# Weights handed over transposed, W3·W4 folded in two halves, and the first row blocks of W3 and W4 loaded as fp32 and cast on chip

**Profile.** One profiled execution on the slowest core, in us unless ns is written; L12 is line 12 of the kernel. 1 busy time (PEld: TensorE's weight loads), 2 busy tenths in 40 slices (PEclk: granted clock), 3 DMA queues, 4 the chain that ended last, 5 costly groups with the idle time before them and its releaser, 6 DMA issues.

```text
span 1234.5 us, 16974 instructions; the slowest of 8 cores (1229.9 to 1234.5 us)
## 1 busy us (share of the span) xinstructions
PE 1215.0 (98%) x5822; PEld 557.9 (45%) x5822; DVE 701.2 (57%) x1239; ACT 273.4 (22%) x499; POOL 177.8 (14%) x125
## 2 busy tenths in 40 slices
PE   7999999999999999999999999999999999999998
PEld 4454444444444444444444444444444444444443
DVE  4458460878787775454544545455454554645553
ACT  3453333122122221121111211212112112121120
POOL 2332124666662100000000000000000000000000
PEclk9999999999999999999999999999999999999999
DMA  9899674476664544242442424424254342533433
GB/s 137 201 245 232 148 149 139 165 218 220 215 225 144 146 93 112 43 120 61 111 111 61 120 53 118 111 60 120 44 128 99 73 119 44 128 83 88 112 81 90
DMA packets 202324, 153.21 MB, mean 124 GB/s; under 512 B 170984, under 2 KB 173056, under 8 KB 201216
## 3 DMA queue, kind: packets, MB, share of 16 engines
q1 hardware_dynamic: 195424, 135.32, 43.3%
q0 software_dynamic: 5456, 8.39, 4.6%
q10 hardware_dynamic: 1360, 8.41, 1.9%
HBM read 76.60 MB, written 41.94 MB: 96 GB/s over the span
## 4 chain that ended last, share of the span: by engine, by line
PE 91%; DMA 4%; DVE 4%; issue 1%; POOL 0%; SPq 0%; ACT 0%; DVEq 0%; POOLq 0%; ACTq 0%
PE ring L1109 36%; PE po L1156 18%; PE pf L1156 13%; PE pf L927 4%; PE po L927 4%; PE ring L945 4%; PE ring L1036 2%; DMA y<-x 2%; DVE T L580 1%; PE po L1064 1%; PE pf L1070 1%; DMA T<-x 1%; PE po L1057 1%; PE po L997 1%; PE pf L945 1%; DMA V<-W 1%
## 5 line engine op out<-in xcount | busy, mean ns | idle before, releaser
L1109 PE MATMUL ring<-XT,gq 128*128 128x512 bf16 x2048 | 452.5, 379 | 0.0
L632 DVE TENSOR_REDUCE mx<-ring 128x1 f32<-128x512 f32 x256 | 176.2, 690 | 239.6 <-PE ring L1109 239.4
L1109 PEld LDWEIGHTS ring<-XT,gq 128*128 128x128 bf16 x2048 | 200.4, 98 | 241.6
L892 ACT ACTIVATE Et<-ring,ngm 128x1024 bf16<-128x1024 f32 x128 | 141.5, 1110 | 629.6 <-DVE ngm L645 618.7
L1156 PE MATMUL po<-T,PT 128*128 128x512 bf16 x512 | 119.7, 383 | 2.1 <-DVE PT L681 2.1
L1156 PE MATMUL pf<-V,PT 128*128 128x512 bf16 x512 | 115.7, 379 | 0.0
L1156 PE MATMUL po<-V,PT 128*128 128x512 bf16 x512 | 115.6, 379 | 0.0
L945 PE MATMUL ring<-XT,T 128*128 128x512 bf16 x448 | 101.4, 379 | 0.0
L1156 PEld LDWEIGHTS po<-T,PT 128*128 128x128 bf16 x512 | 50.5, 99 | 64.0 <-issue 4.7
L1156 PEld LDWEIGHTS po<-V,PT 128*128 128x128 bf16 x512 | 50.1, 98 | 60.4
L1156 PEld LDWEIGHTS pf<-V,PT 128*128 128x128 bf16 x512 | 50.1, 98 | 60.4
(11 more groups left out here) (129 smaller groups left out, 1008.6 us busy)
## 6 DMA issues: line engine op xcount, KB each, us to landing
T<-x SPq DMA_DIRECT2D x30, 512.0 KB, 5.4
y<-y_scratch SPq DMA_DIRECT2D x30, 512.0 KB, 4.6
out<-y SPq DMA_DIRECT2D x30, 512.0 KB, 3.8
y<-x SPq DMA_DIRECT2D x26, 512.0 KB, 5.3
y_scratch<-y SPq DMA_DIRECT2D x18, 512.0 KB, 3.8
gq<-q_scratch SPq DMA_DIRECT2D x32, 256.0 KB, 3.1
q_scratch<-PT ACTq DMA_DIRECT2D x7, 1024.0 KB, 7.9
y_scratch<-T SPq DMA_DIRECT2D x14, 512.0 KB, 3.5
```

What stands on the lines that cost most here:

```text
L632: e.reduce_max(mx8[:, b:b + 1], bank[b % 4], axis=AX.X).then_inc(s_smx, 1)
L892: e.activation(Et[:, a:a + 1024], ring[:, 1024 * v:1024 * (v + 1)], AF.Exp, bias=ngm[:, h:h + 1], scale=SCALE, accum_out=r4[:, t % 2, 2 * ...
L1109: mm = e.matmul(bank[b], gq[:, t % 2, c, :], XT[:, c, tb * 512:(tb + 1) * 512], start=(c == 0), stop=(c == 7))
```

**Old kernel.**

| | before |
|---|---|
| median of 3 runs | 1236.04 us |
| profiled execution: its time / span of its slowest core | 1236.01 / 1234.5 us |
| TensorE matmul busy | 1215.0 us, 98% |
| VectorE / ScalarE / GpSimd busy | 57% / 22% / 14% |
| TensorE in 0 to 10 us / 10 to 20 / 20 to 50 | 1.30 / 9.48 / 30.00 us busy |
| granted TensorE clock | 9 of 9 tenths in all slices |

**Reference program.**

```python
xn = layernorm(x)                                  # x: (8, 4096, 1024) fp32
Q, K, V = xn @ W1 + b1, xn @ W2 + b2, xn @ W3 + b3 # W: 1024 x 1024
attn = softmax(Q @ K.T / 32)
a = (attn @ V) @ W4 + b4
# ffn: W_real, W_imag (512 x 512) unfolded from the small tensors G1, G2
real = x_re @ W_real.T - x_im @ W_imag.T + bias_real
imag = x_re @ W_imag.T + x_im @ W_real.T + bias_imag
out = x + a + concat(real, imag)                                   # x_re, x_im: halves of the columns of xn
```

**Modification.** The host hands over W1, W2 and W3 transposed, the biases as columns and G1, G2 already spread. The transposes of W3, W2 (TensorE) and W1 (DMA) fall away. W3·W4 is done in two parts, first row blocks 0 to 3, then 4 to 7, for all 8 × 2 output tiles: ScalarE copies the first part to SBUF in fp32, VectorE adds the second. The two products with a replicated bias row (b3·W4 and u) become 64 matmuls with one column each. Row block 0 of W3 and of W4 comes as fp32 from SyncE's queue; ScalarE and VectorE cast it.

```diff
 def sync_program(e):
-        e.wait_ge(d_w4b, 16)
+        e.dma_start(w30, w3_d[rows(0), :]).then_inc(d_w30, 16)
+        e.dma_start(w40, w4_d[rows(0), :]).then_inc(d_w40, 16)
         for k in range(4):
+            e.wait_ge(d_w34[5 if k < 2 else 7], 32)
             e.dma_start(xg[k], x_d[rows(k), :]).then_inc(d_xg[k], 16)
...
-            if k in (11, 13, 15, 17):
...
-                    e.dma_start_transpose(W1T[:, :, rows(m)], W1raw[:, m, :]
 def gpsimd_program(e):
+        for j in range(1, 8):
+            load_rows(W3T, w3_d, j, 1, d_w34[j])
+            load_rows(W4raw, w4_d, j, 1, d_w34[j])
...
 def vector_program(e):
-        for n in range(4):
-            weight_op(n)
...
+        def add_w34(m, h):
+            e.wait_ge(s_w34m, 16 + 8 * h + m + 1)
+            if m == 0:
+                e.wait_ge(s_w34p, 8 * h + 8)
+            e.tensor_add(W34[:, m, 512 * h:512 * (h + 1)], part[h][:, m, :], fbank[m]
+                         ).then_inc(s_w34e, 1)
+        e.wait_ge(d_w40, 16)
+        e.tensor_copy(W4raw[:, 0, :], w40).then_inc(s_w40, 1)
...
+        for m in range(8):
+            add_w34(m, 0)
         stats(0)
         stats(1)
+        add_w34(0, 1)
         shift(0)
+        add_w34(1, 1)
+        shift(1)
+        for m in range(2, 6):
+            add_w34(m, 1)
+        evict_group(("xn", 0))
+        add_w34(6, 1)
+        add_w34(7, 1)
         stats(2)
-        shift(1)
-        evict_group(("xn", 0))
         shift(2)
         stats(3)
...
 def scalar_program(e):
+        def keep_w34(m, h):
+            e.wait_ge(s_w34m, 8 * h + m + 1)
+            e.activation(part[h][:, m, :], fbank[m], AF.Identity).then_inc(s_w34p, 1)
+        e.wait_ge(d_w30, 16)
+        e.activation(W3T[:, 0, :], w30, AF.Identity).then_inc(s_w30, 1)
+        for h in range(2):
+            for m in range(8):
+                keep_w34(m, h)
 def tensor_program(e):
+        def fold34(q, h):
+            def mac(m, j):
+                return e.matmul(fbank[m], W3T[:, j, rows(m)], W4half[h][:, j, :],
+                                start=(j == 4 * q), stop=(j == 4 * q + 3))
+            def free(m):
+                n = 16 * q + 8 * h + m
+                if 8 <= n < 24:
+                    e.wait_ge(s_w34p, n - 7)
+                elif n >= 24:
+                    e.wait_ge(s_w34e, n - 23)
+            for j in (4 * q, 4 * q + 1):
+                if h == 0:
+                    if j == 0:
+                        e.wait_ge(s_w30, 1)
+                        e.wait_ge(s_w40, 1)
+                    else:
+                        e.wait_ge(d_w34[j], 32)
+                    for m in range(8):
+                        if j == 4 * q:
+                            free(m)
+                        mac(m, j)
+            if h == 0:
+                e.wait_ge(d_w34[4 * q + 2], 32)
+                e.wait_ge(d_w34[4 * q + 3], 32)
+            for m in range(8):
+                if h == 1:
+                    free(m)
+                    mac(m, 4 * q)
+                    mac(m, 4 * q + 1)
+                mac(m, 4 * q + 2)
+                mac(m, 4 * q + 3).then_inc(s_w34m, 1)
+        fold34(0, 0)
+        fold34(0, 1)
+        fold34(1, 0)
+        fold34(1, 1)
         turn(("xn", 0))
         turn(("xn", 1))
...
-        def u_row():
...
+        def u_col():
+            for m in range(8):
                 for j in range(8):
-                    mm = e.matmul(bank[2 + h], b2rep[:, j, :],
-                                  W1T[:, j, h * 512:(h + 1) * 512],
+                    mm = e.matmul(bank[2][:, m:m + 1], W1T[:, j, rows(m)], b2c[:, j:j + 1],
                                   start=(j == 0), stop=(j == 7))
```

More of the change, by code:

```diff
@@ L36, in build_nc @@
     x_d = nc.dram_tensor("x", [T, D], F32, kind="ExternalInput").ap()
[L37 to L42, removed]
+    w1_d = nc.dram_tensor("W1T", [D, D], F32, kind="ExternalInput").ap()
+    w2_d = nc.dram_tensor("W2T", [D, D], F32, kind="ExternalInput").ap()
+    w3_d = nc.dram_tensor("W3T", [D, D], F32, kind="ExternalInput").ap()
     w4_d = nc.dram_tensor("W4", [D, D], F32, kind="ExternalInput").ap()
+    b1_d = nc.dram_tensor("b1", [128, 8], F32, kind="ExternalInput").ap()
+    b2_d = nc.dram_tensor("b2", [128, 8], F32, kind="ExternalInput").ap()
+    b3_d = nc.dram_tensor("b3", [128, 8], F32, kind="ExternalInput").ap()
     b4_d = nc.dram_tensor("b4", [D], F32, kind="ExternalInput").ap()
[L45 to L48, removed]
+    g1r_d = nc.dram_tensor("G1R", [128, 512], F32, kind="ExternalInput").ap()
+    g2r_d = nc.dram_tensor("G2R", [128, 64], F32, kind="ExternalInput").ap()
+    g1i_d = nc.dram_tensor("G1I", [128, 512], F32, kind="ExternalInput").ap()
+    g2i_d = nc.dram_tensor("G2I", [128, 64], F32, kind="ExternalInput").ap()
     br_d = nc.dram_tensor("brl", [512], F32, kind="ExternalInput").ap()
@@ L55, in build_nc @@
     q_d = nc.dram_tensor("q_scratch", [NGRP, 128, 4096], BF16, kind="Internal").ap()
+    cb_d = nc.dram_tensor("cb_scratch", [D], F32, kind="Internal").ap()
+    u_d = nc.dram_tensor("u_scratch", [D], F32, kind="Internal").ap()
     es = ExitStack()
@@ L79, in build_nc @@
     XS2 = E(nc.sbuf_tensor("XS2", [128, 4, 128], BF16))
-    b1c = E(nc.sbuf_tensor("b1c", [128, 8], BF16))
+    bc = E(nc.sbuf_tensor("bc", [128, 3, 8], BF16))
+    rowc = E(nc.sbuf_tensor("rowc", [128, 2, 8], F32))
     cc = E(nc.sbuf_tensor("cc", [128, 9], F32))
@@ L134, in build_nc @@
     aflat = A.rearrange("p a n -> p (a n)").bitcast(F32)
[L135 to L138, removed]
     g1x = [Wf[:, :, 1024 + 256 * ri:1280 + 256 * ri].bitcast(F32)
@@ L143, in build_nc @@
            for ri in range(2)]
[L144 to L147, removed]
+    bcol = cb[:, 0:24]
+    b1c, b2c, b3c = bc[:, 0, :], bc[:, 1, :], bc[:, 2, :]
+    w30, w40 = y[:, 1, :], Et[:, 0:2048].bitcast(F32)
+    part = [aflat.rearrange("p (m n) -> p m n", m=8),
+            V[:, 0:8, :].bitcast(F32)]
     gtf = gtflat.bitcast(F32)
@@ L165, in build_nc @@
     b21, b22 = V[:, 16:32, 0:512], V[:, 16:32, 512:1024]
[L167 to L171, removed]
+    fbank = [bank[0], bank[1], obank[2], obank[3], obank[0], obank[1], bank[2], bank[3]]
     def sem(name):
         return E(nc.semaphore(name))
-    s_gtp, s_w3tp, s_w34m = sem("gtp"), sem("w3tp"), sem("w34m")
-    s_xtp, s_vmm, s_w2tp = sem("xtp"), sem("vmm"), sem("w2tp")
-    s_cm, s_am, s_ubm = sem("cm"), sem("am"), sem("ubm")
+    s_w34m, s_xtp, s_vmm, s_cbm = sem("w34m"), sem("xtp"), sem("vmm"), sem("cbm")
+    s_cm, s_am, s_um = sem("cm"), sem("am"), sem("um")
     s_gmm, s_smm, s_vp = sem("gmm"), sem("smm"), sem("vp")
@@ L195, in build_nc @@
     s_ye, s_yf, s_yh = sem("ye"), sem("yf"), sem("yh")
-    s_g2e, s_g1x, s_g2x = sem("g2e"), sem("g1x"), sem("g2x")
-    s_ln, s_rstd, s_w34e = sem("ln"), sem("rstd"), sem("w34e")
+    s_ln, s_rstd = sem("ln"), sem("rstd")
+    s_w30, s_w40 = sem("w30"), sem("w40")
+    s_w34p, s_w34e = sem("w34p"), sem("w34e")
     s_vev, s_ae, s_gev, s_exp, s_f = sem("vev"), sem("ae"), sem("gev"), sem("exp"), sem("f")
@@ L202, in build_nc @@
     s_xs, s_t1, s_t4 = sem("xs"), sem("t1"), sem("t4")
-    d_g1 = [sem("d_g1r"), sem("d_g1i")]
-    d_g2, d_bb, d_bc = sem("d_g2"), sem("d_bb"), sem("d_bc")
-    d_w1t = [sem(f"d_w1t{k}") for k in range(4)]
[L207 to L211, removed]
+    d_g, d_bb, d_bc = sem("d_g"), sem("d_bb"), sem("d_bc")
+    d_w30, d_w40 = sem("d_w30"), sem("d_w40")
+    d_w34 = [sem(f"d_w34{k}") for k in range(8)]
+    d_cbs, d_cbl = sem("d_cbs"), sem("d_cbl")
+    d_us, d_ul = sem("d_us"), sem("d_ul")
+    d_w2t = [sem(f"d_w2t{k}") for k in range(4)]
+    d_w1t = [sem(f"d_w1t{k}") for k in range(4)]
     d_xg = [sem(f"d_xg{k}") for k in range(4)]
@@ L221, in step_groups @@
     def step_groups(k):
[L222 to L226, removed]
+        return [("xn", k + 2)] if k + 2 < NPE else []
+    groups = [("xn", 0), ("xn", 1)] + [g for k in range(NT) for g in step_groups(k)]
     seq = {g: q for q, g in enumerate(groups)}
@@ L249, in sync_program @@
     def sync_program(e):
-        for ri, g1 in enumerate((g1r_d, g1i_d)):
-            e.dma_start(g1n[ri], bass.AP(g1.tensor, 0, [[32, 128], [1, 32]])
-                        ).then_inc(d_g1[ri], 16)
-        e.wait_ge(d_w4b, 16)
+        e.dma_start(w30, w3_d[rows(0), :]).then_inc(d_w30, 16)
+        e.dma_start(w40, w4_d[rows(0), :]).then_inc(d_w40, 16)
         for k in range(4):
+            e.wait_ge(d_w34[5 if k < 2 else 7], 32)
             e.dma_start(xg[k], x_d[rows(k), :]).then_inc(d_xg[k], 16)
+        for ri, (g1, g2) in enumerate(((g1r_d, g2r_d), (g1i_d, g2i_d))):
+            e.dma_start(g1x[ri].rearrange("p q b c -> p q (b c)"),
+                        g1.rearrange("p (q n) -> p q n", q=4)).then_inc(d_g, 16)
+            e.dma_start(g2x[ri].rearrange("p c e -> p (c e)"), g2).then_inc(d_g, 16)
         for k in range(NT):
@@ L392, in gpsimd_program, with load_rows @@
     def gpsimd_program(e):
-        def load_pair(dst, src, k, done):
```

(237 more changed lines are left out.)

31 lines of the change are left out of this document (4 added, 27 removed).

**Outcome.** Slower: a run takes 3.0% more time than it did.

The kernel became slower: 1275.85 us in the median of 4 runs (1260.76 to 1279.09) beside 1236.05 us before, a ratio of 1.0298 with a 95% interval of 1.0196 to 1.0400. An execution in which a whole die or both have a mean granted clock of 0.81 to 0.95, as happens to the kernel before too (1489.22 us in one), is left out of the ratios. The spread of the four runs is itself part of the answer, and the spans by core show why.

What follows compares the result with a forecast made beforehand. TensorE was taken to bound the kernel from 20 us on: about 3.6 us less work after V of tile 0 starts, plus 0.5 us for a later start, gave 1233.0 us, about 3 us faster, range 1228.5 to 1237.5 us.

Steps and rivals of the forecast that it cites:

- what counts is when V of tile 0 starts ... and how much TensorE work follows it: Whole kernel: TensorE hardly idles from 20 us on, so V's start, 50.48 us before, and TensorE work behind it set the time.
- The work gone after V's start: TensorE behind V of tile 0: W2's transposes save 3.5 us, row u 3.6 becomes 1.7, b3 adds 1.7; about 3.6 less.
- V's start near 51 us: Start of V of tile 0: VectorE's order puts tile 2's statistics near 46.5 us; nothing won, perhaps 0.5 us lost.
- TensorE won't set the start any more: Before V of tile 0: despite TensorE work gone, VectorE's order rules from the second part's first tile at 31 us.
- The other side: Load phase: shared DMA engines and lower TensorE clock put V near 56 us, costing 5.5 us, 1238.0 us; slower had 0.13.

**Why the prediction was wrong.**

The forecast was 1233.0 us with a range of 1228.5 to 1237.5. Two costs are missing from its sum. The main cause of the loss that every core has is the detour of two rows (b3·W4 and u) through DRAM, stored in 1024 pieces of 4 bytes each. Stored as 128 pieces of 32 bytes, with nothing else altered, the cores whose clock stays up end at 1233.3 us and not at 1256.9: 23.6 us. Added alone to the kernel before, two stores of this form lengthen it from about 1238 to 1265 us. The second cost falls on pairs of cores and so on the time of the slowest: TensorE stands still ahead of V of tile 0, and some pairs then work for about 160 us at a granted clock of 0.81. The wider stores alone bring the kernel from 1275.85 to 1263.9 us, and filling the standstill from there to 1236.7.

- **"what counts is when V of tile 0 starts ... and how much TensorE work follows it"**, the premise of the sum, failed: it leaves out the waits of TensorE behind V's start. The sum priced the one-column matmuls (1.7 us forecast, 1.74 measured) and put the way of their result to a row at nothing. It isn't on TensorE's path by its own wait, but by what it does to others: while a store is under way, 12.5 to 27 us, transposes of x tiles that take 4.2 us in the median take up to 19.7, x tiles come late too, and TensorE waits 19.2 us in all, in the mean of the cores with no long stretch of low clock. The remaining 4 us of the 23.6 fit the half clock after each wait; that share is by subtraction. The Trainium skill's "DMA: Bandwidth & Descriptors", in Specifications, says that transfers under 512 bytes are done by read-modify-write. That warns of such a store, but 32-byte pieces lie below the same bound and landed in 3 to 8 us, so here the measurement decides: with pieces of 32 bytes, 128 of them, no core of that run waited for a transpose between 60 and 230 us.
- **The work gone after V's start**, 3.6 us by W2's transposes and the row u (3.7 by its rounded terms), fits. With the wider stores and TensorE kept busy, V of tile 0 starts 3.1 us later than before in the mean of the cores (54.2 to 51.1 us) and the cores end 1.4 us earlier in the profiled executions (1230.9 to 1232.3 us), which makes 4.5 us; the cores of one execution differ by as much.
- **V's start near 51 us** was mis-sized by one term, and "TensorE won't set the start any more" is the step that failed in it. VectorE's order of eight adds, two statistics, eight adds and the statistics of tile 2 was right: from the first add to V the forecast had 20 us (31 to 51), and 55.47 − 36.03 = 19.4 us were measured. But the first add of the second part of W3·W4 comes at 36.03 us, not 31, and it waits for TensorE. The first part waits until 18.99 us for weights and then does 12 matmuls in 5.05 us (18.99 to 24.04), at the granted clock of 0.60 to 0.72 in these stretches, and from there TensorE works without a gap until the first add. Putting the statistics of tile 2 ahead of the adds changed nothing, as the adds then come later and the tile's constants still behind them.
- **The other side**, 1238.0 us by V starting at 56 us, named the start almost to the number (55.5 us in the mean), and its two reasons, TensorE waiting between blocks and working slower then. What it missed is what follows a restart. TensorE stands still from 48.6 to 54.7 us, V starts at a granted clock of 0.50 (1.2 GHz), returns to 1.00 (2.4 GHz), and a few us later, in most executions, one or two pairs of cores have 0.81, between the two levels, for about 160 us. This accounts for the difference between 1260.76 us in the run without such a pair and 1274 to 1279 us in the others. 26 matmuls that nobody reads, put into the wait, brought the kernel with wider stores from 1263.9 to 1236.7 us, on another chip. What then still lies above 1233.0 us is for the most part V's start, 3.1 us later than before where 0.5 was forecast.

The Trainium skill's "TensorE: Matmul & The Clock Gate", under Seeing it yourself in Part 1, describes a peak-current limiter that takes a die to 13/16 of full clock. The 0.81 in the profile agrees with this number. That it takes a whole die fits the trace with wider stores, where it was cores 4 to 7, and not the others, where it was single pairs (cores 0 and 1 after the change). That it lasts as long as the load does not agree: with the wider stores it ended near 223 us with TensorE busy throughout. Why some pairs go to 0.81 behind a standstill and others don't stays open.

Why a store in packets of 4 bytes keeps the DMA engines from others for so long, even when most of its packets are through, and whether their number or their size does it, stays open: the run with wider pieces changed both. Whether it needs the casting loads that share the engines is open too; every kernel here has them.

**What to carry to other kernels.**

Before a column goes through DRAM to become a row, count the pieces of the store and look at what else is in the DMA engines in the 20 us after it; 8 numbers per partition side by side cost no wait on any core of the run that changed this alone, single numbers cost 12 us per store. And when work moves off TensorE, ask whether TensorE now has to stand still where it used to be busy: a wait of 6 us ahead of a dense stretch cost up to 27 us behind it, and with matmuls that nobody reads in it the time was back at that of the kernel before.

**What the runs showed of the hardware.**

- A store of 4 KB can hold up the other queues of a core: 22 to 71 GB/s over 10 us on all queues together, with the DMA engines counted as busy, whether 881 of its packets of 4 bytes lay in these 10 us or none (core 3); 250 GB/s in the same stretch with 32-byte pieces.
- A granted TensorE clock of 0.81 after a restart, on pairs of cores, for about 160 us: 63 to 223 us with the wider stores, 107 to 270 and 213 to 376 us on two pairs of the kernel before with the 4-byte stores added. With TensorE kept busy ahead of the same steps no pair had it in nine of ten executions.
